# A four-layer network on one core: weights and activations of two feed-forward layers as bf16 parts, a reordered gradient and ScalarE masks in test-time training, and a norm placed ahead of a weight merge

**Profile.** The page is one execution under the profiler, slowest core; times in us unless marked ns, Lnnn a source line. Parts: engine busy times, 40 slices in busy tenths (PEclk is TensorE's granted clock), DMA queues, the critical chain, the costliest instruction groups (busy, mean ns, idle before and its releaser), DMA issues. The chain is left out here.

```text
span 2433.5 us, 38258 instructions
## 1 busy us (share of the span) xinstructions
PE 1807.6 (74%) x14281; PEld 1271.1 (52%) x14281; DVE 1325.4 (54%) x3460; ACT 643.3 (26%) x1198; POOL 739.9 (30%) x1025
## 2 busy tenths in 40 slices
PE   4699999987995546662996878888875895955652
PEld 2344444665773235552575657777753464534542
DVE  4476677241223599998314267777777404463222
ACT  2145655322221433331211111111121211433220
POOL 4211111022005146660310044444410002026884
PEclk9789999988997879996997955555567896868897
DMA  3701020073322112211001800000000000076856
GB/s 102 153 10 48 7 53 2 1 272 106 101 63 82 35 49 73 79 52 35 1 1 34 142 2 2 2 2 2 2 1 26 12 1 24 1 200 145 179 94 154
DMA packets 113233, 142.94 MB, mean 59 GB/s; under 512 B 36663, under 2 KB 93532, under 8 KB 112924
## 3 DMA queue, kind: packets, MB, share of 16 engines
q1 hardware_dynamic: 95516, 111.13, 16.4%
q0 software_dynamic: 15360, 27.28, 5.5%
q10 hardware_dynamic: 2176, 2.10, 0.3%
HBM read 97.42 MB, written 43.02 MB: 58 GB/s over the span
## 5 line engine op out<-in xcount | busy, mean ns | idle before, releaser
L577 DVE TENSOR_REDUCE a_negmax<-ps 128x1 f32<-128x512 f32 (+3 forms) x384 | 207.3, 555 | 82.9 <-PE ps L408 37.6
L1228 POOL TENSOR_TENSOR s_drive<-s_size,s_b_wide 128x1024 f32<-128x1024 f32 x64 | 150.6, 2354 | 138.2 <-DVE s_h L1383 70.9
L543 ACT ACTIVATE a_prob<-ps 128x1024 f32<-128x1024 f32 (+1 forms) x192 | 155.3, 810 | 109.9 <-PE ps L438 71.5
L1283 PE MATMUL ps<-ident,s_part 128*128 128x128 f32 x1024 | 130.3, 281 | 64.9 <-DVE s_part L1391 64.9
L1283 PEld LDWEIGHTS ps<-ident,s_part 128*128 128x128 f32 x1024 | 124.2, 195 | 75.5 <-DVE s_part L1391 70.8
L1383 DVE TENSOR_TENSOR_SCAN s_h<-ps,s_drive 128x1024 f32<-128x1024 f32 x64 | 146.6, 2290 | 2.6 <-POOL s_drive L1228 2.6
L97 PE MATMUL ps<-ident,xn 128*128 128x128 f32 x224 | 45.8, 370 | 119.9 <-DVE xn L84 118.3
L405 PE MATMUL ps<-a_k_stack,a_q_stack 96*128 96x512 bf16 (+3 forms) x384 | 131.0, 344 | 4.6 <-DVE a_negmax L577 2.8
L1427 PE MATMUL ps<-xnT,f_w1T 128*128 128x512 f32 x256 | 115.7, 613 | 11.6 <-DVE f_w2T L2414 7.6
L1438 PE MATMUL ps<-f_w2T,f_hT 128*128 128x256 f32 x512 | 116.7, 386 | 5.2 <-DVE f_hT L1620 5.2
L1979 PE MATMUL ps<-t_g,t_k_tok 128*64 128x8 f32 x1024 | 65.8, 255 | 69.2 <-DVE t_g L2273 69.2
(11 more groups left out here) (462 smaller groups left out, 4119.5 us busy)
## 6 DMA issues: line engine op xcount, KB each, us to landing
s_b_wide<-s_b_rows SPq DMA_DIRECT2D x32, 512.0 KB, 3.7
m_w_gu<-L_ffn_gate_up SPq DMA_DIRECT2D x64, 192.0 KB, 3.3
a_parts<-a_part SPq DMA_DIRECT2D x48, 128.0 KB, 2.0
a_q_stack<-a_parts SPq DMA_DIRECT2D x96, 64.0 KB, 3.0
a_k_stack<-a_parts SPq DMA_DIRECT2D x96, 64.0 KB, 3.1
m_w_d<-L_ffn_down SPq DMA_DIRECT2D x64, 96.0 KB, 3.9
m_w<-L_ffn_w13T SPq DMA_DIRECT2D x2, 2728.0 KB
m_xe_rows<-m_zeros SPq DMA_DIRECT2D x13, 384.0 KB, 5.7
```

The source lines that it names most:

```text
L543: act.activation(prob[:, s % 2, i % 2 * 2:i % 2 * 2 + 2, q0:CH], ps[:, bank:bank + 2, q0:CH], ACT.Exp).then_inc(exp_ready, 1)
L577: dve.tensor_reduce(negmax[:, g % 2, r, h, i:i + 1], ps[:, PIECE_BANK + every % 2, 0:w], AX.X, ALU.max, negate=True).then_inc(max_ready, 1)
L1228: pool.tensor_tensor(drive[:, s % 2, :], dtx[:, c, span(i)], b_wide[:, i % WIDE, :], ALU.mult).then_inc(drive_ready, 1)
L1283: mm = pe.matmul(y_at(t, s % DC), part[:, s % 2, t * P:(t + 1) * P], ident[:, :], start=False, stop=s % PER_B >= PER_B - DC, skip_group_ch ...
```

**Starting point.**

| what | value |
|---|---|
| span of the profiled execution | 2433.5 us (its own time 2435.73 us) |
| PE busy | 1807.6 us (74%) |
| DVE busy | 1325.4 us (54%) |
| ACT busy | 643.3 us (26%) |
| POOL busy | 739.9 us (30%) |
| both layers, "up", L1427, PE | 115.7 us busy |
| both layers, "down", L1438, PE | 116.7 us busy |
| first feed-forward layer | from 1104.5 to about 1290 us |
| 1264 to 1290, 1184 to 1224 us, granted TensorE clock | 0.87, 1.00 |
| loop of test-time training | from about 1407 to 1790 us, granted clock 0.50 from 1490 on |
| second feed-forward layer, 1910 to 1990 us | PE busy 80.0 of 80 us, clock 1.00 |
| last attention starts at | 2018.1 us |

**Task.**

```python
# block 4: feed-forward, ternary weights in groups of 64
def ternary(w):
    wb = w.astype(bfloat16).reshape(-1, 64)
    scale = clip(mean(abs(wb)), 1e-8)
    q = clip(round(wb / scale), -1, 1)
    return w + stop_gradient((q * scale).reshape(w.shape) - w)   # = q * scale in value
h = square(relu(x @ ternary(W_fc).T))            # 256 -> 1024
x = x + rms_norm(h) @ ternary(W_proj).T          # 1024 -> 256

# block 5: test-time training, 32 heads of 8, chunks of 16 tokens, 64 chunks in order
Z = xk @ W + b
xh = (Z - mean(Z)) / std(Z)
gxh = (gamma * xh + beta - (xv - xk)) * gamma
grad = (8 * gxh - sum(gxh) - xh * sum(gxh * xh)) / (8 * std(Z))
Z_bar = xq @ W - eta * tril(xq @ xk.T) @ grad + b - tril(eta) @ grad
W = W - (last_eta * xk).T @ grad ;  b = b - sum(last_eta * grad)
out = xq + layer_norm(Z_bar)

# block 6: feed-forward, weights sign(w) * (abs(w) >= 0.7 * mean(abs(w)))
x = x + gelu(x @ w1_q.T + b1) @ w2_q.T + b2

# block 7: latent attention
c = x @ W_to_kv.T @ W_compress.T                 # then LN, rope, causal softmax, and
out = z @ W_to_kv + z @ W_out_res.T + b_out_res  # z = o @ W_comp2lat.T
```

**Patch.** Feed-forward: the ternary weights are kept in bf16. The normed activations and the hidden tiles are each written as three bf16 parts (a rounded copy, the rounded rest, and what is left of it), and each float32 matmul becomes three bf16 matmuls. ScalarE makes the first two parts; GpSimd (activations) or VectorE (hidden tiles) subtracts. The down products of the chunk before stand between the ups of a chunk. In the first layer two float32 passes over the weights are left out, the weights are turned as bf16, and the sum of squares is taken in halves of 64 tokens. Test-time training: the rate is multiplied into gain and target ahead of the gradient, and ten ScalarE copies with a mask as scale take the place of four GpSimd products. Last attention: the norm stands ahead of the merge, which waits for its own seven loads only, and the bias is added after the compression.

```diff
 def forward_tensor(pe, f, extra=None):
-            for c in range(DC):
-                mm = pe.matmul(f.ps[:, s % UP_BANKS, :], f.w1T[:, c, m * P:(m + 1) * P],
-                               f.xnT[:, c, ch * CH:(ch + 1) * CH], start=c == 0, stop=c == DC - 1)
+        for c in range(DC):
+            for b in range(BITS):                      # BITS = 3
+                mm = pe.matmul(f.ps[:, s % UP_BANKS, :], f.w1T[:, c, m * P:(m + 1) * P],
+                               f.xpart[:, b, c, ch * CH:(ch + 1) * CH], start=c == 0 and b == 0,
+                               stop=c == DC - 1 and b == BITS - 1)
...
         for m in range(FC):
+            for b in range(BITS):
+                mm = pe.matmul(f.ps[:, DOWN_BANK + d % 2, 0:D], f.hpart[:, b, ch % 2, m, t * P:(t + 1) * P],
+                               f.w2T[:, m, :], start=m == 0 and b == 0, stop=m == FC - 1 and b == BITS - 1)
...
+def downs_after(m):
+    return {3: [0], 5: [1], 7: [2, 3]}.get(m, [])
+def first_part(act, f, s):
+    act.activation(f.hpart[:, 0, ch % 2, m, :], f.h[:, s % RING, :], ACT.Copy).then_inc(f.h1_ready, 1)
+def rest_of(dve, f, s):
+    dve.tensor_tensor(f.rest[:, s % RING, :], f.h[:, s % RING, :], f.hpart[:, 0, ch % 2, m, :], ALU.subtract)
+def second_part(act, f, s):
+    act.activation(f.hpart[:, 1, ch % 2, m, :], f.rest[:, s % RING, :], ACT.Copy).then_inc(f.h2_ready, 1)
+def third_part(dve, f, s):
+    dve.tensor_tensor(f.hpart[:, 2, ch % 2, m, :], f.rest[:, s % RING, :], f.hpart[:, 1, ch % 2, m, :], ALU.subtract)
...
 def forward1(core):
-                dve.tensor_tensor(flat, q[:, :, :], w[:, :, :], ALU.subtract).then_inc(quant, 1)
-                dve.wait_ge(quant, 11)
-                dve.tensor_tensor(w[:, :, :], w[:, :, :], flat, ALU.add).then_inc(w_ready, 1)
+                dve.sem_inc(w_ready, 1)
...
-                        mm = pe.matmul(ps[:, DOWN_BANK + d % 2, D:D + 1], sq[:, ch % 2, m, t * P:(t + 1) * P],
-                                       ones[:, :], start=m == 0, stop=m == FC - 1)
+                        for k in range(2):
+                            at = t * P + k * (P // 2)
+                            mm = pe.matmul(ps[k * (P // 2):(k + 1) * (P // 2), DOWN_BANK + d % 2, D:D + 1],
+                                           sq[:, ch % 2, m, at:at + P // 2], ones[:, :], start=False, ...)
...
 def ttt2(core):
+                    for h in range(8):
+                        act.activation(k_wide[:, m % 2, :, h, :].rearrange("p (b c) t -> p b c t", b=B), k_in, ACT.Copy,
+                                       scale=con["row_head"][:, h:h + 1]).then_inc(k_ready, 1)
+                    if m >= 3:
+                        act.wait_ge(out_done, m - 2)
+                    for k in range(TG):
+                        act.activation(q_wide[:, m % 3, :, k * MB:(k + 1) * MB].rearrange("p (b c) t -> p b c t", b=B), q_in,
+                                       ACT.Copy, scale=con["row_group"][:, k * TD:k * TD + 1]).then_inc(q_ready, 1)
...
+                    if m + 2 < STEPS2:
+                        masked(m + 2)
...
-                    dve.tensor_tensor(u_rate[:, :, :], u[:, :, :], spread_over(rate[:, :], 2, TD), ALU.mult)
...
-                    dve.tensor_tensor(G[:, :, :], G[:, :, :], spread_over(rate[:, :], 2, TD), ALU.mult)
...
+                    dve.tensor_tensor(u2[:, :, :], u[:, :, :], by_row, ALU.mult).then_inc(u2_ready, 1)
...
+                    dve.tensor_tensor(Hr[:, :, :], H[:, :, :], by_row, ALU.mult).then_inc(Hr_step, 1)
...
 def attention3(core):
-                pool.wait_ge(w_in, 16 * NLOAD)
+                pool.wait_ge(merge_in, 16 * MERGES)
                 pool.tensor_tensor(w_both[:, :], w_lat[:, :], w_res[:, :], ALU.add).then_inc(both_ready, 1)
+                pool.wait_ge(w_in, 16 * NLOAD)
+                pool.wait_ge(comp_ready, 1)
...
-                act.wait_ge(merge_done, 1)
...
-                norm_scalar(act, n)
+                act.wait_ge(n.mv_ready, NT)
+                act.activation(n.std[:, :], n.mv[:, :, 1], ACT.Sqrt, bias=n.eps[:, 0:1]).then_inc(n.std_ready, 1)
...
+                    if g == 0:
+                        act.wait_ge(merge_done, 1)
```

More of the change, by code:

```diff
@@ L1397, with __init__ @@
 FC = FF // P
+BITS = 3
+RING = 3
+UP_BANKS = 4
+DOWN_BANK = 4
 class FeedForward:
[L1403 to L1407, removed]
+    def __init__(self, core, ctx, layer, n):
+        self.ps, self.x, self.xnT, self.n = core.ps, core.x, core.xnT, n
+        self.w1T = core.sb(ctx, layer + "_w1T", [P, DC, FF], BF16)
+        self.w2T = core.sb(ctx, layer + "_w2T", [P, FC, D], BF16)
+        self.xpart = core.sb(ctx, layer + "_xpart", [P, BITS, DC, TOK], BF16)
+        self.h = core.sb(ctx, layer + "_h", [P, RING, CH])
+        self.rest = core.sb(ctx, layer + "_rest", [P, RING, CH])
+        self.hpart = core.sb(ctx, layer + "_hpart", [P, BITS, 2, FC, CH], BF16)
@@ L1408, in __init__ @@
         self.weights_ready = core.sem(layer + "_weights_ready")
+        self.x1_ready = core.sem(layer + "_x1_ready")
+        self.xrest_ready = core.sem(layer + "_xrest_ready")
+        self.x2_ready = core.sem(layer + "_x2_ready")
+        self.x3_ready = core.sem(layer + "_x3_ready")
         self.up_done = core.sem(layer + "_up_done")
-        self.h_ready = core.sem(layer + "_h_ready")
+        self.up_read = core.sem(layer + "_up_read")
+        self.h1_ready = core.sem(layer + "_h1_ready")
@@ L1411, in __init__ @@
+        self.rest_ready = core.sem(layer + "_rest_ready")
+        self.h2_ready = core.sem(layer + "_h2_ready")
+        self.h3_ready = core.sem(layer + "_h3_ready")
         self.down_done = core.sem(layer + "_down_done")
         self.res_ready = core.sem(layer + "_res_ready")
-UP_BANKS = 4
-DOWN_BANK = 4
-def forward_tensor(pe, f, extra=None):
-    def up(ch):
-        for m in range(FC):
-            s = ch * FC + m
-            if s >= UP_BANKS:
-                pe.wait_ge(f.h_ready, s - UP_BANKS + 1)
-            for c in range(DC):
-                mm = pe.matmul(f.ps[:, s % UP_BANKS, :], f.w1T[:, c, m * P:(m + 1) * P],
-                               f.xnT[:, c, ch * CH:(ch + 1) * CH], start=c == 0, stop=c == DC - 1)
[L1429 to L1442, removed]
-    for ch in range(NCH):
[L1445 to L1448, removed]
@@ new lines, in pair, with split_scalar @@
+    def pair(self, g):
+        return slice(2 * g * P, (2 * g + 2) * P)
+def split_scalar(act, f):
+    for g in range(PAIRS):
+        at = f.pair(g)
+        act.wait_ge(f.n.xnT_ready, g + 1)
+        act.activation(f.xpart[:, 0, :, at], f.xnT[:, :, at], ACT.Copy).then_inc(f.x1_ready, 1)
+        if g >= 1:
+            act.wait_ge(f.xrest_ready, g)
+            act.activation(f.xpart[:, 1, :, f.pair(g - 1)], f.xnT[:, :, f.pair(g - 1)], ACT.Copy).then_inc(f.x2_ready, 1)
+    act.wait_ge(f.xrest_ready, PAIRS)
+    act.activation(f.xpart[:, 1, :, f.pair(PAIRS - 1)], f.xnT[:, :, f.pair(PAIRS - 1)], ACT.Copy).then_inc(f.x2_ready, 1)
@@ new lines, in split_pool, with last @@
+def split_pool(pool, f):
+    def last(g):
+        at = f.pair(g)
+        pool.wait_ge(f.x2_ready, g + 1)
+        pool.tensor_tensor(f.xpart[:, 2, :, at], f.xnT[:, :, at], f.xpart[:, 1, :, at], ALU.subtract).then_inc(f.x3_ready, 1)
+    for g in range(PAIRS):
+        at = f.pair(g)
+        pool.wait_ge(f.x1_ready, g + 1)
+        pool.tensor_tensor(f.xnT[:, :, at], f.xnT[:, :, at], f.xpart[:, 0, :, at], ALU.subtract).then_inc(f.xrest_ready, 1)
+        if g >= 1:
+            last(g - 1)
+    last(PAIRS - 1)
@@ new lines, in first_part @@
+def first_part(act, f, s):
+    ch, m = s // FC, s % FC
+    if ch >= 2:
+        act.wait_ge(f.down_done, (ch - 1) * TPC)
+    act.activation(f.hpart[:, 0, ch % 2, m, :], f.h[:, s % RING, :], ACT.Copy).then_inc(f.h1_ready, 1)
+def second_part(act, f, s):
+    ch, m = s // FC, s % FC
+    act.wait_ge(f.rest_ready, s + 1)
+    act.activation(f.hpart[:, 1, ch % 2, m, :], f.rest[:, s % RING, :], ACT.Copy).then_inc(f.h2_ready, 1)
+def rest_of(dve, f, s):
+    ch, m = s // FC, s % FC
+    dve.wait_ge(f.h1_ready, s + 1)
+    if s >= RING:
+        dve.wait_ge(f.h3_ready, s - RING + 1)
+    dve.tensor_tensor(f.rest[:, s % RING, :], f.h[:, s % RING, :], f.hpart[:, 0, ch % 2, m, :],
+                      ALU.subtract).then_inc(f.rest_ready, 1)
@@ new lines, in third_part, with up, down @@
+def third_part(dve, f, s):
+    ch, m = s // FC, s % FC
+    dve.wait_ge(f.h2_ready, s + 1)
+    dve.tensor_tensor(f.hpart[:, 2, ch % 2, m, :], f.rest[:, s % RING, :], f.hpart[:, 1, ch % 2, m, :],
+                      ALU.subtract).then_inc(f.h3_ready, 1)
+def downs_after(m):
+    return {3: [0], 5: [1], 7: [2, 3]}.get(m, [])
+def forward_tensor(pe, f, extra=None):
+    def up(ch, m):
+        s = ch * FC + m
+        if s >= UP_BANKS:
+            pe.wait_ge(f.up_read, s - UP_BANKS + 1)
+        for c in range(DC):
[3 more added lines that the diff above has]
+                               stop=c == DC - 1 and b == BITS - 1)
```

(102 more changed lines are left out.)

203 lines of the change are left out of this document (101 added, 102 removed).

**Predicted.** Four changed stages were each bound by something else: both feed-forward layers by TensorE, test-time training by a 64-step chain. Net 27, 17 and 19 us, less 2 to 3 us, plus 9 us, sum to 70 us: 2370 us, between 2348 and 2400.

**Outcome.** Faster: a run takes 2.5% less time than it did.

The kernel after takes 2378.5 us (median of four runs, 2376.08 to 2380.08), the kernel before beside it 2439.97 us. The ratio is 0.9746, with a 95% interval of 0.9729 to 0.9763: 61.5 us less, or 2.5%. The profiled executions span 2374.4 and 2433.5 us.

The account below looks back on a forecast made before the run.

Parts of the forecast that it names:

- Ups and downs get a quarter shorter on TensorE: Both feed-forward layers: three bf16 matmuls replace each float32 one, a quarter off ups and downs, 27 us a layer.
- The half-width sum of squares gives 8 us more: First feed-forward layer: taking the sum of squares at half width may save 8 us more.
- 20 us are given back in the first layer and 10 us in the second: Feed-forward losses: 20 us for first chunk, tail and GpSimd's splits beside quantization; 10 us for ScalarE's three passes.
- Two passes of 4.4 us vanish and turning gets 3 us shorter: Feed-forward weights: two passes of 4.4 us over them vanish, and turning them gets 3 us shorter.
- VectorE's three operations per hidden tile: Feed-forward: up to 0.95 us each, 2.85 us a tile; 91 us plus 10 us of residuals, close to TensorE's 105 us.
- the pacing by VectorE: First feed-forward layer: part of the gain is lost because VectorE paces it; called more likely than the slower ending.
- a product leaves the chain: Test-time training, 64 steps of 6.07 us: one product goes, 0.32 us; net 0.3 us a step, 19 us.
- The first twenty copies on ScalarE: Test-time training: the first masks take 2 to 3 us of the 19 us gained.
- ScalarE's ten copies fit in: Test-time training: ScalarE waits 5.15 us in each step, so ten copies of about 0.2 us fit in.
- The feared 2 us a step: Test-time training: copies falling between Z and its square cost 128 us more, about 2498 us; not expected, slower has chance 0.03.
- The last attention gives 9 us: Last attention: the norm waits for the merge, which starts 14 us into the stage; norm first gives 9 us less.

**Why the prediction was nearly right.**

**The kernel gets faster, to 2370 us within 2348 to 2400.** It took 2378.5 us. Of the 70 us expected, 61.5 us came. The main cause of the outcome is the three-part bf16 product in both feed-forward layers, with the halved sum of squares: with these layers put back alone the kernel took 2411.6 us, 35 us of the 61.5 us, and their two stages shrank by 25.5 and 9.3 us. The halved sum is 8.4 us of that: with it alone at full width the first layer took 8.4 us more. Test-time training gave 12.9 us and the last attention 13.9 us. That the total came so near is in part luck: the last attention gave 4.9 us more than expected, and this covers part of what the second layer (7.7 us) and test-time training (some 3.6 us) fell short.

**Ups and downs get a quarter shorter on TensorE, 27 us a layer.** In a stream without waits at a granted clock of 1.00 they got a quarter shorter: the two float32 matmuls of a tile's up took 1.75 us and the six of bf16 1.34 us, the eight of a down 3.70 us and its twenty-four 2.79 us. In busy time over the layers it was a fifth: 25.3 us less in the first layer and 21.4 us in the second, where a part ran at a granted clock of 0.50.

**The half-width sum of squares gives 8 us more.** It saved 0.68 us in each of 16 groups, 10.9 us of TensorE, of which 8.4 us arrived at the stage's end.

**20 us are given back in the first layer and 10 us in the second.** Some loss of this kind came in both, but the second layer's was mis-sized and misplaced: 17 us were expected there and 9.3 us came. The step that failed is the sentence that gave back "10 us in the second, where ScalarE has three passes". The loss was for the most part not in the passes over the hidden tiles but ahead of them. The splits of the normed activations pair GpSimd with VectorE's quantization, and each waits out the other's instructions: in the first layer a subtraction of 1.15 us took up to 5.33 us, a weight pass of 4.42 us took 5.3 us. In the second layer the ups started 3.9 us later in the stage, ScalarE, behind GpSimd in its own program, read the first bank 12.0 us after the first up, TensorE stood still for 5.7 us, and the granted clock was 0.50 when it went on. With the second and third part of the activations left out, and as many matmuls, the kernel took 2349.9 us: 12.8 us less in the second layer, 10.2 us in the first. The second layer then ended 22.1 us below the kernel before, with 26.1 us of TensorE's busy time saved behind the first up, so 4 us are all that is left for the passes over the hidden tiles.

**Two passes of 4.4 us vanish and turning gets 3 us shorter.** They vanished and the first up was no earlier: 51.5 us after the stage's start in both kernels. GpSimd's splits ate it all; with the splits left out the weights were quantized 8.9 us earlier in the stage and turned in 5.7 us instead of 7.2 us, so turning is 1.6 us shorter and not 3 us. The prediction had named the splits inside its 20 us for the first layer, and that sum held, 27 us expected and 25.5 us measured: of savings of 25.3, 10.9, 8.9 and 1.6 us some 21 us were given back, 10.4 us ahead of the first up and, by difference, some 11 us behind it.

**VectorE's three operations per hidden tile, up to 2.85 us, stay close to TensorE's pace.** They took 2.65 us, of which 0.83 us is, by the trace, waiting for GpSimd's square. TensorE waited for them 9.4 us before the first down, and 2.2 to 3.1 us in each later chunk. This is the pacing by VectorE that the prediction had named as a risk.

**Test-time training: a product leaves the chain, 0.32 us; 0.3 us a step in all.** The sum per step was met, 6.07 to 5.77 us, 18.7 us over the loop. The split of it was not: the new order alone, with the masks back on GpSimd, took a step to 5.93 us, 0.14 us, and in the last two steps, where GpSimd makes no masks in any kernel, the order was worth 0.06 us. The rest is the quieter GpSimd. The first twenty copies on ScalarE were forecast at 2 to 3 us; the first gradient came 3.8 us later in its stage. Another 2.0 us went behind the loop, 82.7 to 84.6 us for the same instructions; the prediction had nothing there, and the cause stays open (with the layers put back it was 82.6 us).

**ScalarE's ten copies fit in.** They did: 2.6 us in each step, after the square, and 2.47 us of ScalarE's waiting stay. The feared 2 us a step did not come.

**The last attention gives 9 us.** It gave 13.9 us, so this term was too small. The norm's root came 12.1 us earlier in its stage, since it no longer waits for the last load and the merge. Up to the end of the compression 2.2 us more were won, and 0.4 us lost behind it. The 2.2 us go with a TensorE clock of 0.93 instead of 0.50 in the pairs of tiles; that the clock makes it is read from the traces, and not tried alone. Nor was the early norm put back alone.

**What to carry to other kernels.**

Where float32 products bind a stage and one operand is exact in bf16, three bf16 products were a fifth cheaper in TensorE's busy time here (a quarter in a stream without waits), but other engines have to make the parts: price their work beside what the others do at that moment, not in an empty machine. GpSimd's work beside VectorE's two-operand passes cost both of them, and an engine that waits for GpSimd in program order hands the delay on. Here the weights' first copy came 4.8 us after TensorE began to turn them, against 0.6 us without the splits; putting the copies that TensorE needs first ahead of the others is the next thing to try, and was not run. When a step of a dependent chain gets shorter for two reasons at once, their shares depend on which is taken first (0.14 and 0.16 us, or 0.25 and 0.06 us here); the steps in which one of them is absent, the last two of the loop, show the second pair without a run.

**What the runs showed of the hardware.**

- Small operations suffer most: a VectorE operation on 128x64 elements took 0.18 us alone and 1.01 us beside GpSimd's subtraction of 1.15 us, in the first layer's quantization.

```profile
1126.18 1.15 POOL L1459 TENSOR_TENSOR xnT<-xnT,f_xpart 128x512 f32<-128x512 f32 x1
1126.36 1.01 DVE L1685 TENSOR_SCALAR f_scale<-f_mean 128x64 bf16<-128x64 bf16 x1
```

- Column sums of a float32 tile go with the loading of weights: 16 records of 128 columns took 1.71 us and 32 records of 64 columns 1.03 us, at a granted clock of 1.00. Half the width was 0.60 of the time. Over the first layer the weight loads of these sums were busy 31.1 us and their matmuls 29.5 us before, 16.2 and 17.6 us after.
- Untouched stages of the same program (all that runs ahead of the first feed-forward layer) ended between 1103.8 and 1107.5 us in the six profiled kernels that share them with the kernel after, and test-time training with the same code took 553.1 to 556.4 us. Differences of 3 us in these stages are no finding here. The two feed-forward layers vary less: with the same code the first took 180.2 to 180.8 us in three kernels and the second 128.6 to 130.0 us in four.
